# A gated feed-forward walked batch by batch with streamed weights, with the next batch's cross attention between its matmuls

### What does this kernel compute?

```python
# x, ctx: (4, 512, 512) float32
x = x + mlstm_attention(layernorm(x), ctx)          # not touched
x = x + mixture_of_experts(layernorm(x))            # 16 experts, 4 per token, and a shared one

def cross(Q, K, V):                                 # per batch b
    s = sigmoid(einsum('bdn,bdm->bnm', Q, K) / sqrt(512))
    return einsum('bvn,bnm->bvm', V, s)
x = x + cross(layernorm(x), ctx, ctx)

def ffn(x, w_gate, w_up, w_down):                   # 512 -> 2048 -> 512
    h = silu(x @ w_gate.T) * (x @ w_up.T)
    return h @ w_down.T
x = x + ffn(layernorm(x), w_gate, w_up, w_down)
```

### Which lines change?

The feed-forward has the same 32 units, but unit v is block v % 8 of batch v // 8. A unit's gate, up and down weights are loaded and split anew in each unit (four times as many weight loads and splits), into two buffers each, the remainder over the raw weights. The barrier between attention and feed-forward is gone. Only the attention of batch 0 runs ahead of the feed-forward, by tiles and pairs of tiles. That of batch b + 1 is spread over the eight units of batch b: gathers in units 0 and 1, combining in 1 and 2, context splits in 2 and 4, queries in 3, scores in 3 and 4, values in 5 and 6, and the turn of the next inputs in 7. Score and value results use the banks pD that down uses too. Product and silu share one buffer (`fsg`), and X of a batch is stored when its eight units are done. All loops of these stages are unrolled.

```diff
+        wgu_hi = a4("wgu_hi", [P, 2, 2, KC * BLK], F32R)
+        wgu_raw = Arena(nc, a4.at)("wgu_raw", [P, 2, 2, KC * BLK])
+        wgu_lo = a4("wgu_lo", [P, 2, 2, KC * BLK], F32R)
...
-        G = a4("G", [P, CPB, TOPK, E])
+        G = a4("G", [P, 2, TOPK, E])
...
+        def unit(v):
+
+            return v // NBLK, v % NBLK, v // NBLK + 1
...
+        def s_pair(blk):
+
+            return range(2 * (blk - 3), 2 * (blk - 3) + 2) if blk in (3, 4) else range(0)
+
+        def o_pair(blk):
+
+            return range(2 * (blk - 5), 2 * (blk - 5) + 2) if blk in (5, 6) else range(0)
...
+            def load_gu(v):
+                blk, p = v % NBLK, v % 2
+                if v >= 2:
+                    sp.wait_ge(fgu, HCB * (v - 1))
+                sp.dma_start(wgu_raw[:, p, 0], w_gateT[blk]).then_inc(wgu_loaded[p], 16)
+                sp.dma_start(wgu_raw[:, p, 1], w_upT[blk]).then_inc(wgu_loaded[p], 16)
...
+            def gather(t):
+                n = g_slot(t)
+                if t >= 4:
+                    pool.wait_ge(g_used, t - 1)
+                for k in range(TOPK):
+                    pool.indirect_dma_start(out=g_rows(t, k), out_offset=None, in_=Ys,
+                                            in_offset=bass.IndirectOffsetOnAxis(ap=slot[:, t, k:k + 1], axis=0)).then_inc(g_loaded[n], 16)
...
+            for v in range(UNITS):
+                b, blk, nb = unit(v)
+                if v + 1 < UNITS:
+                    wgu_split(v + 1)
+                if nb < B and blk in (0, 1):
+                    for t in range(CPB * nb + 2 * blk, CPB * nb + 2 * blk + 2):
+                        gather(t)
+                h_split(v)
+                if nb < B and blk == 2:
+                    k_split(nb)
+                if nb < B and blk == 4:
+                    v_split(nb)
+                if v >= 1:
+                    wdn_split(v)
...
+            for v in range(UNITS):
+                b, blk, nb = unit(v)
+                if nb < B and blk == 3:
+                    q_split(nb)
+                if v + 1 < UNITS:
+                    wgu_split(v + 1)
+                gated(v)
+                if v >= 1:
+                    wdn_split(v)
+                if nb < B:
+                    if blk == 0:
+                        k_split(nb)
+                        v_split(nb)
+                    for n in s_pair(blk):
+                        s_gate(nb, n, pD[:, n % 2])
+                    if blk == 6:
+                        std_f(nb)
+                    if blk == 7:
+                        f_split(nb)
...
+                if nb < B:
+                    if blk in (1, 2):
+                        tiles = range(CPB * nb + 2 * (blk - 1), CPB * nb + 2 * blk)
+                        combine(tiles)
+                        stats_x(tiles)
+                    if blk == 2:
+                        measure(nb)
+                    if blk == 3:
+                        queries(nb)
+                    if blk == 7:
+                        norm_f(nb)
+                gate_f(v)
...
+                if v >= 1:
+                    add_f(v - 1)
...
+            def gate_up_f(v):
+                p, b = v % 2, v // NBLK
+                pe.wait_ge(wgu_lo_made, v + 1)
+                pe.wait_ge(f_lo_ready, CPB * (b + 1))
                 for j in range(HCB):
-                    pe.wait_ge(fh_ready, done(HCB * v + j - 2))
+                    if v >= 1:
+                        pe.wait_ge(fh_ready, HCB * (v - 1) + j + 1)
...
+            def pieces(v):
+                b, blk, nb = unit(v)
+                if nb == B or blk < 3:
+                    return
+                if v >= 2:
+                    pe.wait_ge(fadd, CPB * (v - 1))
+                for n in s_pair(blk):
+                    s_of(nb, n, pD[:, n % 2])
+                for i in o_pair(blk):
+                    o_of(nb, i, pD[:, i % 2])
+                if blk == 7:
+                    f_turn(nb)
+
+            def pieces_kept(v, tt):
+
+                b, blk, nb = unit(v)
+                if nb == B:
+                    return
+                if tt >= 2:
+                    for n in s_pair(blk)[tt - 2:tt - 1]:
+                        pe.wait_ge(s_sig, KC * nb + n + 1)
+                    for i in o_pair(blk)[tt - 2:tt - 1]:
+                        pe.wait_ge(o_added, CPB * nb + i + 1)
+                if blk == 7:
+                    pe.wait_ge(f_lo_ready, CPB * nb + tt + 1)
...
+                    if v + 1 < UNITS:
+                        pieces_kept(v + 1, tt)
...
             f_turn(0)
...
+            for v in range(UNITS):
+                gate_up_f(v)
+                pieces(v)
+                if v >= 1:
+                    down_f(v - 1)
+            down_f(UNITS - 1)
```

More of the change, by code:

```diff
@@ L11 @@
 from contextlib import ExitStack, contextmanager
-from itertools import chain
 import concourse.bass as bass
@@ new lines, in build @@
+        wdn_lo = a4("wdn_lo", [P, 2, HCB * E], F32R)
+        r1_hi = a4.at + 4 * KC * 512
+        r_hi = a4("r_hi", [P, 2, KC, 512], F32R)
+        r1_lo = a4.at + 4 * KC * 512
+        r_lo = a4("r_lo", [P, 2, KC, 512], F32R)
+        k_hi = a4("k_hi", [P, CPB, E], F32R)
+        v_hi = a4("v_hi", [P, KC, S], F32R)
+        s_hi = a4("s_hi", [P, KC, E], F32R)
+        sf = Arena(nc, a4.at)("sf", [P, KC, E])
+        s_lo = a4("s_lo", [P, KC, E], F32R)
+        first_g = [Arena(nc, r1_hi)("g2", [P, TOPK, E]), Arena(nc, r1_lo)("g3", [P, TOPK, E])]
@@ L291, in build @@
         dve_step, act_step, pool_step = sem("dve_step"), sem("act_step"), sem("pool_step")
-        stage_done = [sem(f"stage_done{k}") for k in range(6)]
+        stage_done = [sem(f"stage_done{k}") for k in range(4)]
         x_loaded = [sem(f"x_loaded{b}") for b in range(B)]
@@ L325, in build @@
         ys_written = [sem(f"ys_written{q}") for q in range(2)]
-        g_loaded = [sem(f"g_loaded{i}") for i in range(CPB)]
+        g_loaded = [sem(f"g_loaded{i}") for i in range(4)]
         g_used, k_loaded, v_loaded = sem("g_used"), sem("k_loaded"), sem("v_loaded")
@@ L421, in weights_loaded, with q_measured, f_measured, g_slot @@
             return 80 * (i + m // 2 + 1 - skipped)
[L425 to L445, removed]
+        def unit(v):
+            return v // NBLK, v % NBLK, v // NBLK + 1
+        def q_measured(b, i=CPB - 1):
+            return i + 1 if b == 0 else CPB + b
+        def f_measured(b, pair=1):
+            return 2 * B + (pair + 1 if b == 0 else 2 + b)
+        def g_slot(t):
+            return t if t < 4 else t % 2
+        def g_rows(t, k):
+            return G[:, g_slot(t), k, :] if g_slot(t) < 2 else first_g[t - 2][:, k, :]
+        def s_pair(blk):
+            return range(2 * (blk - 3), 2 * (blk - 3) + 2) if blk in (3, 4) else range(0)
+        def o_pair(blk):
+            return range(2 * (blk - 5), 2 * (blk - 5) + 2) if blk in (5, 6) else range(0)
         def tbank(i):
@@ L557, in _ @@
             stage_end(sp, 3)
[L559 to L570, removed]
@@ new lines, in load_dn, with store_out @@
+            def load_dn(v):
+                blk, p = v % NBLK, v % 2
+                if v >= 2:
+                    sp.wait_ge(fdn, CPB * (v - 1))
+                sp.dma_start(wdn_raw[:, p], w_downT[blk]).then_inc(wdn_loaded[p], 16)
+            def store_out(b):
+                sp.wait_ge(fadd, CPB * NBLK * (b + 1))
+                sp.dma_start(out[b].rearrange("(i p) f -> p i f", p=P), X[:, CPB * b:CPB * (b + 1), :]).then_inc(out_written, 16)
+            for v in range(2):
+                load_gu(v)
+                load_dn(v)
@@ new lines, in _ @@
+            for v in range(UNITS):
+                b, blk, nb = unit(v)
+                if blk == 0 and nb < B:
+                    sp.wait_ge(s_done, KC * nb)
+                    load_k(nb)
+                    sp.wait_ge(o_done, CPB * nb)
+                    load_v(nb)
+                if v + 2 < UNITS:
+                    load_gu(v + 2)
+                if v >= 1 and v + 1 < UNITS:
+                    load_dn(v + 1)
+                if blk == 0 and b >= 1:
+                    store_out(b - 1)
@@ L589, in _ @@
         def _(pool):
-            for s in (gw_lo, dw_lo, fw_lo, fh_lo_ready, y_added):
+            for s in (gw_lo, dw_lo, y_added):
                 pool.sem_inc(s, 2)
@@ L732, in _ @@
             stage_end(pool, 3)
[L735 to L742, removed]
@@ new lines, in wgu_split, with wdn_split, h_split @@
+            def wgu_split(v):
+                p = v % 2
+                pool.wait_ge(wgu_hi_made, v + 1)
+                pool.tensor_tensor(wgu_lo[:, p], wgu_raw[:, p], wgu_hi[:, p].bitcast(F32), ALU.subtract).then_inc(wgu_lo_made, 1)
+            def wdn_split(v):
+                p = v % 2
+                pool.wait_ge(wdn_hi_made, v + 1)
+                pool.tensor_tensor(wdn_lo[:, p], wdn_raw[:, p], wdn_hi[:, p].bitcast(F32), ALU.subtract).then_inc(wdn_lo_made, 1)
+            def h_split(v):
+                for j in range(HCB):
```

(278 more changed lines are left out.)

289 lines of the change are left out of this document (59 added, 230 removed).

### Where does the old version spend its time?

The page is one execution under the profiler, slowest core; times in us unless marked ns, Lnnn a source line. Parts: engine busy times, 40 slices in busy tenths (PEclk is TensorE's granted clock), DMA queues, the critical chain, the costliest instruction groups (busy, mean ns, idle before and its releaser), DMA issues.

```text
span 1491.5 us, 22191 instructions
## 1 busy us (share of the span) xinstructions
PE 1259.0 (84%) x7384; PEld 1037.6 (70%) x7384; DVE 712.0 (48%) x1228; ACT 583.8 (39%) x1010; POOL 659.4 (44%) x416
## 2 busy tenths in 40 slices
PE   5546728887899999999962877799999999999998
PEld 2246617776788888878751655688888888888886
DVE  5359896395444444444436998542222222222222
ACT  1446622444566667666651433331211112121111
POOL 0079823324666667667637772123313132331311
PEclk9869875799999999999985988899999999999999
DMA  7088620321698999989957561201001010100002
GB/s 238 27 244 246 178 72 1 113 71 50 220 284 286 288 277 290 278 275 273 264 192 234 168 189 56 85 1 43 8 36 43 0 42 0 42 0 0 0 29 85
DMA packets 90437, 194.96 MB, mean 131 GB/s; under 512 B 13200, under 2 KB 29584, under 8 KB 90384
## 3 DMA queue, kind: packets, MB, share of 16 engines
q1 hardware_dynamic: 77744, 152.83, 32.1%
q0 software_dynamic: 12640, 41.43, 9.8%
HBM read 160.67 MB, written 33.55 MB: 130 GB/s over the span
## 4 chain that ended last, share of the span: by engine, by line
PE 59%; DVE 9%; DMA 4%; issue 3%; POOL 2%; ACT 2%; SPq 1%; DVEq 0%; ACTq 0%; POOLq 0%
PE pB L1528 9%; PE pB L1530 8%; PE pB L1529 8%; PE pA L1528 4%; PE pA L1529 4%; PE pA L1530 4%; PE pA L1669 2%; DVE X L1382 2%; PE pD L1700 2%; DMA dn_raw<-downT 2%; PE pD L1530 2%; PE pC L1530 2%; PE pD L1529 2%; PE pC L1529 2%; PE pD L1528 2%
## 5 line engine op out<-in xcount | busy, mean ns | idle before, releaser
L767 POOL TENSOR_TENSOR fh_lo<-fh,fh_hi 128x512 fp32r<-128x512 f32 x64 | 81.5, 1295 | 400.0 <-ACT fh_hi L1021 400.0
L693 POOL TENSOR_TENSOR gu_lo<-gu_raw,gu_hi 128x1536 fp32r<-128x1536 f32 x49 | 170.8, 3487 | 142.9 <-ACT gu_hi L885 142.9
L1487 DVE TENSOR_TENSOR fh<-fsg,pB 128x512 f32<-128x512 f32 x64 | 44.0, 688 | 321.7 <-ACT fsg L1017 321.7
L1017 ACT ACTIVATE fsg<-pA 128x512 f32<-128x512 f32 x64 | 38.4, 600 | 404.7 <-PE pB L1530 404.7
L1528 PE MATMUL pB<-gu_hi,x_hi 128*128 128x384 f32 x440 | 160.9, 366 | 4.2 <-DVE x_lo L1295 4.2
L1529 PE MATMUL pB<-gu_lo,x_hi 128*128 128x384 f32 x440 | 151.3, 344 | 0.0
L1530 PE MATMUL pB<-gu_hi,x_lo 128*128 128x384 f32 x440 | 151.1, 343 | 0.0
L713 POOL DMA_INDIRECT xr<-Xt,rowtok x94 | 96.7, 1029 | 21.3 <-issue 16.2
L1528 PE MATMUL pA<-f_hi,w_hi 128*128 128x512 f32 x256 | 100.4, 392 | 0.0
L1529 PE MATMUL pA<-f_lo,w_hi 128*128 128x512 f32 x256 | 100.1, 391 | 0.0
L1530 PE MATMUL pA<-f_hi,w_lo 128*128 128x512 f32 x256 | 100.0, 391 | 0.0
(11 more groups left out here) (279 smaller groups left out, 3128.0 us busy)
## 6 DMA issues: line engine op xcount, KB each, us to landing
gu_raw<-gate_upT SPq DMA_DIRECT2D x49, 768.0 KB
Ys<-yo SPq DMA_DIRECT2D x94, 256.0 KB, 4.3
Mb<-M_dram SPq DMA_DIRECT2D x8, 2048.0 KB, 11.1
dn_raw<-downT SPq DMA_DIRECT2D x98, 128.0 KB
dn_raw<-downT SPq DMA_DIRECT2D x49, 192.0 KB
X<-x SPq DMA_DIRECT2D x4, 1024.0 KB, 12.2
ctxTb<-ctxT SPq DMA_DIRECT2D x4, 1024.0 KB, 13.3
cx<-ctx SPq DMA_DIRECT2D x16, 256.0 KB, 5.8
```

The lines of the kernel that those rows point to most:

```text
L693: pool.tensor_tensor(gu_lo[:, p], gu_raw[:, p], gu_hi[:, p].bitcast(F32), ALU.subtract).then_inc(gw_lo, 1)
L767: pool.tensor_tensor(fh_lo[:, k % 2, j], fh[:, j], fh_hi[:, k % 2, j].bitcast(F32), ALU.subtract).then_inc(fh_lo_ready, 1)
L1487: dve.tensor_tensor(fh[:, j], fsg[:, j], pB[:, j], ALU.mult).then_inc(fh_ready, 1)
```

### How long did it take before?

| what | value |
|---|---|
| time, median of 3 runs | 1488.37 us (1486.9 to 1490.76) |
| profiled execution, its own time | 1493.25 us |
| its span in the trace | 1491.5 us |
| TensorE busy (PE) | 1259.0 us, 84% |
| VectorE busy (DVE) | 712.0 us, 48% |
| ScalarE busy (ACT) | 583.8 us, 39% |
| GpSimd busy (POOL) | 659.4 us, 44% |
| mean granted TensorE clock | 0.915 |

### What was predicted before the run?

Feed-forward bound by TensorE; in attention TensorE waits for VectorE and GpSimd. 117 us saved, less 65 and 4, nets 48; with 20 of new waits, 1488 - 48 + 20 = 1460 us, range 1440 to 1482.

### Faster or slower?

Change in run time: -0.31%.

The changed kernel takes 1485.61 us (median of 20 runs, 1480.78 to 1489.84) against 1490.53 us for the kernel before (20 runs): ratio 0.9969, 95% interval 0.9959 to 0.9979. It is faster by 0.3%, some 5 us, where 28 were forecast, and it lies outside the range of 1440 to 1482. The profiled execution has a span of 1483.9 us, 7.6 less than before.

A forecast was written before the change was run, and what follows sets the result against it.

The forecast's parts named there:

- the first unit starts at 843 us, 117 us earlier: Start of feed-forward: scores finished near 818 us, values near 833, the rest about 9 us; start 843 instead of 960.
- The other three batches' 288 matmuls cost 65 us between the units: Attention of three batches, moved between feed-forward units: 288 x 0.2266 = 65 us more on TensorE.
- one more turn 4 us: Turning of inputs in the feed-forward: one more turn of inputs costs 4 us.
- Streamed weights: Feed-forward weights: load, copy and split, 12 us, fit into the 21 us between a buffer's release and its use.
- The forecast's way to a slower kernel: Weight chain, behind ScalarE's and GpSimd's work, 2 us late in 32 units: 64 us of waits, about 1504 us; slower 0.07.
- GpSimd has 52 us of work in units 0 to 2 against 49: GpSimd, units 0 to 2 of a batch: sixteen gathers of 1.08 us and a 5 us split added, 52 us against 49.
- New waits of 7 us a batch, 20 in all: New waits in the feed-forward from GpSimd, VectorE's combining and unit 7's turn: 7 us a batch, about 20 for three.
- 1.19 us each: VectorE's combining: 1.19 us a piece, eight to a unit, behind the gathers and ahead of the gating.

### Why the prediction missed, point by point

Main cause of the measured outcome: the feed-forward did start 117 us earlier, but ahead of unit 3 of each of the first three batches, and of unit 2 of the first, TensorE waited for the gating product, which stood in VectorE's queue behind the combining of the next batch's expert rows. These rows came late, and GpSimd's subtractions stretched their additions. The four waits and the half clock behind them took 27.5 us. With the gathers and the first combining moved a unit earlier and all work kept, these waits vanished and the kernel took 1455.4 us, 30 us less than the changed kernel's 1485.6.

- *Only batch 0's attention stands ahead, so the first unit starts at 843 us, 117 us earlier.* Right in the sum: it started at 841.7 against 958.7. Its parts missed and made up for each other: the scores ended at 823.5 us instead of near 818, the values at 834.5 instead of 833, and the rest took 7.2 us instead of 9.
- *The other three batches' 288 matmuls cost 65 us between the units, one more turn 4 us.* The 65 held. The turn was sized too large: its 16 transposes take 0.109 us each, 1.7 us. (At the half clock 16 of them took 3.7 us in the kernel before.)
- *Streamed weights: the chain of load, copy and split fits between a buffer's release and its use.* Right: in the last batch, with no attention between its units, 576 matmuls took 130 us without a gap, and no wait of TensorE in the changed kernel's feed-forward was for weights. The forecast's way to a slower kernel, this chain 2 us late in all 32 units, did not happen.
- *GpSimd has 52 us of work in units 0 to 2 against 49.* The count did not become a wait of its own: GpSimd stood idle 83.9 us ahead of the weight remainders over the feed-forward, and none of TensorE's matmuls waited for its results. GpSimd cost time by way of VectorE, with rows gathered late and additions stretched.
- *New waits of 7 us a batch, 20 in all.* This is the step that failed. The order was named rightly (combining behind the gathers and ahead of the gating, the turn holding down back), but no sum stood behind the 7 us. The waits came to about 40 us: 27.5 for the gating, 9.8 in the turn, 2.2 for the sigmoid, about 1 at the end. The turn's share is near 3 us a batch; the term of the combining was mis-sized, in three ways:
  - The eight additions were taken at 1.19 us each, 9.5 us together, a mean over attention-stage pieces. That mean is a mixture: in the kernel before, the median addition took 0.75 us and the longest 9.60. In unit 1 the eight took 9.7 us, as priced, but in unit 2 of the changed kernel 11.2 to 12.0 us, as GpSimd's subtractions of 2.4 and 4.6 us fell on them one after the other. With the second subtraction cut to 32 columns and the rest of that remainder left out, the same eight additions took 6.3 to 7.3 us and the kernel 1473.6 us.
  - The rows came late. The gathers were placed in the unit before their combining; eight of them took ten microseconds to issue and about four more to land, and VectorE stood idle for rows 26.4 us in four waits, in front of the gating. The room for two tiles mattered less: GpSimd waited 5.0 us for it in the changed kernel, and 16.6 us with the gathers a unit earlier, where no gating wait was left. The forecast said "behind the gathers" and gave no time for it.
  - A wait of 3.5 to 5.5 us cost more than itself: behind the four gating waits, 18.4 us together, another 9.1 us was lost at half clock, with matmuls 0.43 us apart instead of 0.23. The forecast had no such term.

The stretch is seen in single rows: one addition, with X and the gathered rows both in SBUF, took 6.53 us, beginning beside a GpSimd subtraction of 2.41 us and lasting through the next one of 4.60, while the 64 gating products of the same kernel, with one operand in PSUM, took at most 0.690 us, six of them wholly inside a GpSimd subtraction. The six additions of 5 us and more in the feed-forward ended 0.55 to 0.56 us after a GpSimd subtraction did. The Trainium skill, page "SBUF — State Buffer", section "Who interferes with whom", says that a VectorE instruction with two SBUF inputs contends with a GpSimd instruction that reads SBUF, because its second input comes through the shared read interface; the trace agrees, by these durations.

Lateness and stretch acted on the same waits, and undoing them did not add: with the subtraction out of the way alone the kernel took 1473.6 us, with the gathers and the first combining early alone 1455.4, and with both 1454.6. With the early gathers the additions were still stretched (9.7 to 11.5 us in unit 2), and TensorE did not wait for the gating at all. Putting the gating ahead of the combining in VectorE's queue was not tried.

With the waits for the gating gone the kernel measured 1455.4 us, 5 us under the forecast of 1460, which had allowed for some of them. That nearness is no support for the 7 us a batch: it is another kernel's time.

### What carries over to other kernels?

When work is put between the units of a stage bound by TensorE, list for each in-order engine what the piece stands in front of, and price it at the unit where its data come latest, not at the mean of a row: compare median and longest, as one blocked piece hides in a mean. A piece whose inputs come by DMA should have its transfers issued a unit ahead, and a buffer that lets them; in this kernel even a stretched piece then cost nothing. Count the half clock behind every wait of several microseconds with the wait.

### What did the runs show of the hardware?

Each of the four waits of 3.5 to 5.5 us was followed by 1.5 to 2.7 us lost at the half clock (granted clock 0.83 in the ten microseconds around one of them, 0.50 being 1.2 GHz and 1.00 being 2.4), while the waits of 1.1 us and less for the sigmoid had none behind them. Not every wait of the same length was followed by it: of the three waits of 2.6 us in the turn, one was. Shorter ones could be: with the subtraction out of the way, gating waits of 2.5 and 1.9 us were each followed by some 1.6 us lost at the half clock. The Trainium skill, page "TensorE: Matmul & The Clock Gate", section "What's actually happening", says that the throttled state is the default and that activity releases it; the trace agrees: matmuls start 0.23 us apart ahead of the wait, 0.43 behind it, and 0.23 again once they have run on.

The normalising of the queries (`tensor_scalar`, one input in SBUF, float32) was held by GpSimd too: in unit 3 of the second batch two of them took 6.53 us beside GpSimd's 4.59 us subtraction of the keys and the 2.58 us one behind it, and each ended 0.28 us after a subtraction did; one took 0.53 to 0.60 us in the kernel before. The statistics of X (`BATCH_NORM_STATS2`), also with one SBUF input, were not: in the kernel before three of them ran wholly inside a 4.65 us GpSimd subtraction and took 0.68 us each.
